# Routing of all batches first, placing per share, the shared expert eight steps behind, tile loops written out

### What is the reference?

```python
logits = x @ gate_w.T                        # 4096 tokens x 8 experts
keys = logits + beta                         # the two largest keys choose the experts
weight_k = sigmoid(logits)[chosen_k]
y_e = (silu(x @ gate_proj_w[e]) * (x @ up_proj_w[e])) @ down_proj_w[e]       # 128 -> 256 -> 128
out = sum_k weight_k * y_chosen_k
out = out + (silu(x @ shared_gate_w) * (x @ shared_up_w)) @ shared_down_w    # every token
```

### Which lines change?

One routine for each engine now does norming, turning, logits, placing and shared expert of the first mixture, in steps. The placing of a share stands whole in the step in which its last logits are copied out (step 7 and step 11), ahead of the shared expert's products of the later steps. The shared expert's matmuls up run eight steps behind the batch's first step. The logits have one PSUM bank in place of two. Sigmoid and the weights move behind the shared expert. GpSimd scatters three tiles of the first share before its last rsqrts. TensorE now waits for `experts_ready` of each share at that share's first tile. The loops of the tile stage (and the queue's loops of its loads and stores) are written out, for both mixtures. The second mixture's rank counts share one bank, and the rows made in DRAM are no longer shared by the mixtures.

```diff
+        PLACE_LAG = 4
+        UP_LAG = 8
+        def front_vector(v, gated):
...
+            for s in range(BATCH + UP_LAG + 2):
+                if s < BATCH:
+                    gated(s)
+                    branch[s] = moments(v, s * TPB, (s + 1) * TPB, eps=rms_eps)
+                if 0 <= s - 1 < BATCH:
...
+                    fresh[b] = moments(v, b * TPB, (b + 1) * TPB)
+                if 0 <= s - PLACE_LAG < BATCH:
+                    logits_out(v, 0, s - PLACE_LAG)
+                if 0 <= s - UP_LAG - 2 < BATCH:
+                    b = s - UP_LAG - 2
+                    v.wait_ge(sg("sgs_ready"), b + 1)
+                    if b >= 2:
+                        v.wait_ge(sg("sd_done"), b - 1)
+                    nc.vector.tensor_tensor(hs[:, b % 2], sgs[:, :, :], bank[:, UP_B + 2:UP_B + 4, :],
+                                            ALU.mult).then_inc(sg("hs_ready"), 1)
+                h = places_at(0, s, PLACE_LAG)
+                if h is not None:
+                    v.wait_ge(sg("lg_out"), SHARES[0].b[h + 1])
+                    place0_keys(v, h)
+                    for step in PLACING:
+                        step(v, 0, h)
+            asked_of["memory"] = (branch, fresh)
+            v.wait_ge(sg("pr_ready"), 1)
+            for h in range(SHARES[0].n):
+                weights(v, 0, h)
...
+        def front_tensor(pe):
+            pe.wait_ge(sg("experts_in"), 32)
+            pe.wait_ge(sg("o_gated"), TPB)
+            for s in range(2, BATCH + UP_LAG + 3):
+                if 0 <= s - 3 < BATCH:
+                    b = s - 3
+                    pe.wait_ge(sg("xb_ready"), b + 1)
+                    if b >= 1:
+                        pe.wait_ge(sg("lg_out"), b)
+                    logits(pe, 0, b, L0B)
+                if 0 <= s - 2 < BATCH:
...
+                    turn(pe, 0, b)
+                if 0 <= s - UP_LAG - 3 < BATCH:
+                    b = s - UP_LAG - 3
+                    pe.wait_ge(sg("hs_ready"), b + 2)
...
+                    i.then_inc(sg("sd_done"), 1)
+                h = places_at(0, s, PLACE_LAG)
+                if h is not None:
+                    rank(pe, 0, h)
+                if 0 <= s - UP_LAG < BATCH:
+                    b = s - UP_LAG
+                    pe.wait_ge(sg("o_gated"), GROUPS * TPB)
+                    for c in range(4):
+                        if c == 0 and b >= 1:
+                            pe.wait_ge(sg("sgs_ready"), b)
+                        if c == 2:
+                            pe.wait_ge(sg("hs_ready"), b + 1)
+                        i = nc.tensor.matmul(bank[:, UP_B + c, :], experts_up[:, EXPERTS, c * P:(c + 1) * P],
+                                             xt_all[:, b * SEQ:(b + 1) * SEQ], start=True, stop=True)
+                    i.then_inc(sg("su_done"), 1)
+
+        def front_gpsimd(pool):
+
+            for s in range(BATCH + 1):
+                flow_gpsimd(s, False)
+                if s == BATCH - 1:
+                    scatter_tiles(pool, 0, 0, SHARES[0].t[0], SHARES[0].t[0] + 3, [rows, rows])
+            scatter_tiles(pool, 0, 0, SHARES[0].t[0] + 3, SHARES[0].t[1], [rows, rows])
+            for h in range(1, SHARES[0].n):
+                scatter_tiles(pool, 0, h, SHARES[0].t[h], SHARES[0].t[h + 1], [rows, rows])
...
-        def tiles_on(eng, slot):
-
-            for m in range(ROUND):
-                slot(m, m, 0)
-            with eng.Fori(1, SLOTS // ROUND) as r:
-                for m in range(ROUND):
-                    slot(r * ROUND + m, m, r)
-            for m in range(LAG):
-                slot(SLOTS + m, m, SLOTS // ROUND)
+        def tiles_on(slot):
+
+            for s in range(SLOTS + LAG):
+                slot(s, s % ROUND, s // ROUND)
```

ScalarE's routine, which ends with the Sigmoid:

```diff
+        def front_scalar(act):
+            branch, fresh = asked_of["memory"]
+            for s in range(BATCH + UP_LAG + 4):
...
+                if 0 <= s - UP_LAG - 1 < BATCH:
+                    b = s - UP_LAG - 1
+                    act.wait_ge(sg("su_done"), b + 1)
+                    act.wait_ge(sg("hs_ready"), b + 1)
+                    nc.scalar.activation(sgs[:, :, :], bank[:, UP_B:UP_B + 2, :], ACT.Silu).then_inc(sg("sgs_ready"), 1)
+                if 0 <= s - UP_LAG - 4 < BATCH:
...
+            act.wait_ge(sg("lg_out"), BATCH)
+            nc.scalar.activation(pr[:, :, :], lg[:, :, :], ACT.Sigmoid).then_inc(sg("pr_ready"), 1)
```

More of the change, by code:

```diff
@@ L29, with __init__, batches, of_slot @@
 EXPERTS, MID = 8, 256
[L30 to L35, removed]
+class Shares:
+    def __init__(self, *batches):
+        self.n = len(batches)
+        self.b = [sum(batches[:h]) for h in range(self.n + 1)]
+        self.t = [b * TPB for b in self.b]
+        self.tiles = [n * TPB for n in batches]
+        self.slots = [2 * n * TPB + EXPERTS for n in batches]
+        self.at = [sum(self.slots[:h]) for h in range(self.n + 1)]
+    def batches(self, h):
+        return range(self.b[h], self.b[h + 1])
+    def of_slot(self, s):
+        return next(h for h in range(self.n) if s < self.at[h + 1])
+SHARES = (Shares(4, 4), Shares(4, 4))
+SLOTS = SHARES[0].at[-1]
+ROW_SLOTS = [max(sh.slots[h] for sh in SHARES if h < sh.n) for h in range(max(sh.n for sh in SHARES))]
+SHARE_SLOTS = SHARES[0].slots + SHARES[1].slots
+MAX_SLOTS = max(SHARE_SLOTS)
 STATE = 16
@@ new lines, in front_tensor @@
+        def front_tensor(pe):
+            pe.wait_ge(sg("experts_in"), 32)
+            pe.wait_ge(sg("o_gated"), TPB)
+            for s in range(2, BATCH + UP_LAG + 3):
+                if 0 <= s - 3 < BATCH:
+                    b = s - 3
+                    pe.wait_ge(sg("xb_ready"), b + 1)
+                    if b >= 1:
+                        pe.wait_ge(sg("lg_out"), b)
+                    logits(pe, 0, b, L0B)
+                if 0 <= s - 2 < BATCH:
+                    b = s - 2
+                    pe.wait_ge(sg("xa_ready"), b + 1)
+                    if b >= 1:
+                        pe.wait_ge(sg("xb_ready"), b)
+                    turn(pe, 0, b)
+                if 0 <= s - UP_LAG - 3 < BATCH:
+                    b = s - UP_LAG - 3
+                    pe.wait_ge(sg("hs_ready"), b + 2)
+                    if b >= 1:
+                        pe.wait_ge(sg("acc_ready"), b)
+                    for j in range(TPB):
+                        for m in range(2):
+                            i = nc.tensor.matmul(bank[:, DOWN_B, j * P:(j + 1) * P], hs[:, b % 2, m, j * P:(j + 1) * P],
+                                                 experts_down[:, EXPERTS, m, :], start=(m == 0), stop=(m == 1))
+                    i.then_inc(sg("sd_done"), 1)
[13 more added lines that the diff above has]
+                    i.then_inc(sg("su_done"), 1)
@@ L922, in route_slot_vector @@
             if s < BATCH:
-                lead(s)
+                lead1(s)
             if s >= ROUTE_LAG:
                 b = s - ROUTE_LAG
[L926 to L932, removed]
@@ L934, in route_slot_scalar @@
-        def route_slot_scalar(act, n, s, asked, share):
+                logits_out(v, 1, b)
+                h = places_at(1, s, ROUTE_LAG)
+                if h is not None:
+                    v.wait_ge(sg("lg_out"), BATCH + b + 1)
+                    place1(v, h)
+        def route_slot_scalar(act, s, asked, share):
             if s < BATCH:
                 act.wait_ge(sg("rstd_ready"), asked)
-                layer_norm(rows_of[n], xres, s, twice=(n == 1)).then_inc(sg("xa_ready" if n == 0 else "rows_normed"), 1)
+                layer_norm(rows1, xres, s, twice=True).then_inc(sg("rows_normed"), 1)
@@ L939, in route_slot_scalar @@
             if 1 <= s <= BATCH:
                 b = s - 1
[L941 to L946, removed]
+                act.wait_ge(sg("xa_turned"), BATCH + b + 1)
+                if b >= 2:
+                    act.wait_ge(sg("lg_done"), BATCH + b - 1)
@@ L947, in route_slot_scalar @@
+                nc.scalar.activation(turned(1, b), bank[:, T0 + b % 2, :], ACT.Identity).then_inc(sg("xb_ready"), 1)
+                h = places_at(1, s, ROUTE_LAG)
+                if h is not None:
+                    share(h)
                 if b == BATCH - 1:
-                    share(1)
+                    share(SHARES[1].n - 1)
         def rank(pe, n, h):
-            pe.wait_ge(sg("hot_ready"), n * 2 + h + 1)
+            pe.wait_ge(sg("hot_ready"), shares_before(n, h) + 1)
+            sh = SHARES[n]
@@ L953, in rank @@
             for k, w in enumerate(("before", "ones")):
-                i = nc.tensor.matmul(bank[:, 6 + k, SHARE_T[h] * EXPERTS:SHARE_T[h + 1] * EXPERTS], par(w),
-                                     hot[2][:, SHARE_T[h]:SHARE_T[h + 1], :].rearrange("p t e -> p (t e)"),
-                                     start=True, stop=True)
+                i = nc.tensor.matmul(ranked(n, slice(sh.t[h], sh.t[h + 1]), k), par(w),
+                                     hot[2][:, sh.t[h]:sh.t[h + 1], :], start=True, stop=True)
@@ L957, in rank, with turn, logits @@
```

(132 more changed lines are left out.)

205 lines of the change are left out of this document (80 added, 125 removed).

### Where does the old version spend its time?

One profiled execution on the slowest core, in us unless ns is written; L12 is line 12 of the kernel. 1 busy time (PEld: TensorE's weight loads), 2 busy tenths in 40 slices (PEclk: granted clock), 3 DMA queues, 4 the chain that ended last, 5 costly groups with the idle time before them and its releaser, 6 DMA issues.

```text
span 1147.4 us, 16001 instructions
## 1 busy us (share of the span) xinstructions
PE 775.6 (68%) x3624; PEld 433.4 (38%) x3625; DVE 739.6 (64%) x2071; ACT 550.0 (48%) x1273; POOL 558.7 (49%) x615
## 2 busy tenths in 40 slices
PE   3573888558779999146548888888834209999900
PEld 3322555354546666122213233333314205666600
DVE  5667888766323333669559999999969643333363
ACT  1251111662235555247666666666645315555563
POOL 2102433342773072577217667666756477217164
PEclk9795555659979999668859999999975558999955
DMA  9300000000133242410000000000000013324222
GB/s 341 95 1 0 2 0 1 0 1 14 54 106 112 74 126 85 149 30 23 0 1 0 1 0 1 0 0 0 0 0 0 24 53 119 101 82 126 76 76 80
DMA packets 69854, 56.02 MB, mean 49 GB/s; under 512 B 5680, under 2 KB 65072, under 8 KB 69168
## 3 DMA queue, kind: packets, MB, share of 16 engines
q1 hardware_dynamic: 61328, 35.18, 10.3%
q0 software_dynamic: 8192, 16.79, 5.2%
q10 hardware_dynamic: 288, 3.54, 0.7%
HBM read 29.27 MB, written 26.21 MB: 48 GB/s over the span
## 4 chain that ended last, share of the span: by engine, by line
PE 36%; POOL 20%; DVE 18%; issue 15%; ACT 5%; DMA 3%; DVEq 0%; POOLq 0%; SPq 0%; ACTq 0%
PE bank L1220 12%; PE bank L1238 6%; POOL big L1091 5%; POOL sorted_rows L1078 5%; DVE scratch L1545 4%; POOL scratch L1618 4%; PE bank L1230 3%; POOL rstd L186 3%; DVE scratch L1571 2%; PE bank L1636 2%; PE bank L1215 2%; DVE st L157 2%; ACT big L870 2%; PE bank L349 1%; PE bank L343 1%
## 5 line engine op out<-in xcount | busy, mean ns | idle before, releaser
L1618 POOL TENSOR_TENSOR scratch<-scratch 128x512 f32<-128x512 f32 x128 | 162.5, 1270 | 111.8 <-DVE scratch L1545 109.2
L1091 POOL DMA_INDIRECT big<-made_rows,row_of x128 | 125.7, 982 | 181.5 <-DMA made_rows<-scratch 140.6
L1274 DVE TENSOR_TENSOR scratch<-scratch,bank 128x256 f32<-128x256 f32 x160 | 67.4, 421 | 207.2 <-ACT scratch L1256 207.2
L1636 PE MATMUL bank<-scratch,pk 128*128 128x512 f32 x256 | 149.5, 667 | 34.7 <-POOL scratch L1618 24.7
L1220 PE MATMUL bank<-experts_up,scratch 128*128 x320 | 168.8, 610 | 0.0
L1078 POOL DMA_INDIRECT sorted_rows<-big,row_of x128 | 123.6, 966 | 80.3 <-issue 37.8
L1545 DVE TENSOR_TENSOR_SCAN scratch<-bank,scratch 128x512 f32<-128x512 f32 x128 | 155.7, 1217 | 0.4
L186 POOL TENSOR_TENSOR rstd<-var,pow_c 128x4 f32<-128x4 f32 x72 | 77.8, 1081 | 80.5 <-DVE var L169 44.8
L1256 ACT ACTIVATE scratch<-bank 128x256 f32<-128x256 f32 x160 | 61.3, 383 | 97.7 <-PE bank L1220 97.6
L1594 ACT ACTIVATE scratch<-bank 128x512 f32<-128x512 f32 x128 | 76.2, 595 | 63.0 <-POOL scratch L1618 61.8
L1238 PE MATMUL bank<-experts_down,scratch 128*128 x640 | 98.8, 277 | 0.2
(11 more groups left out here) (259 smaller groups left out, 1463.8 us busy)
## 6 DMA issues: line engine op xcount, KB each, us to landing
scratch<-sorted_rows SPq DMA_DIRECT2D x40, 256.0 KB
made_rows<-scratch SPq DMA_DIRECT2D x40, 256.0 KB, 2.2
sorted_rows<-zeros SPq DMA_DIRECT2D x2, 2560.0 KB, 25.2
experts_up<-up ACTq DMA_DIRECT2D x1, 2304.0 KB, 10.6
xres<-x SPq DMA_DIRECT2D x4, 512.0 KB, 9.0
sorted_rows<-big,row_of POOLq DMA_INDIRECT x128, 2.2
big<-made_rows,row_of POOLq DMA_INDIRECT x128, 2.6
experts_up<-up SPq DMA_DIRECT2D x1, 2048.0 KB, 8.3
```

The lines of the kernel that those rows point to most:

```text
L1091: nc.gpsimd.indirect_dma_start(dst[k][:, t, :], None, made_d[n][h][:, :], bass.IndirectOffsetOnAxis(ap=row_of[:, k, t:t + 1], axis=0)).the ...
L1618: nc.gpsimd.tensor_tensor(yc[:, s % 4], sta[:, s % 2], cs[:, s % 2], ALU.mult).then_inc(sg("yc_ready"), 1)
L1636: nc.tensor.matmul(bank[:, Y_B, :], ident, yc[:, s % 4], start=(s == 0), stop=(s == STATE - 1)).then_inc(sg("y_summed"), 1)
```

### How long did it take before?

| what | us |
|---|---|
| time, median of 3 (1147.18 to 1149.78) | 1149.75 |
| the profiled execution: its time | 1149.17 |
| the profiled execution: its span | 1147.4 |
| window 200 to 325, shared expert up, PE L1115, x64 | 31.1 busy, 630 ns each |
| window 200 to 325, shared expert down, PE L1124, x128 | 15.7 busy, 276 ns each |
| shared expert, gated product on DVE, L1166: starts of three batches | 295.10, 301.17, 307.24 |
| last matmul group of the shared expert, PE L1124 | 308.52, lasting 2.05 |
| ScalarE, table load ahead of Silu, after the Sigmoid | 1.28 |
| scatter, POOL L1078, one indirect DMA in the sequence | 0.96, and 0.30 of issue |
| first tile of the second mixture, PE L1215 | 948.67 |

### Did it help?

Slower: a run takes 0.67% more time than it did.

The changed kernel took 1156.13 us (median of 4 runs, 1155.69 to 1157.64), the kernel before beside it 1148.47 us: 1.0067 of its time, 95% interval 1.0051 to 1.0084. It is slower by 7.7 us, 0.7%; some 20 us less had been forecast.

A forecast was written before the change was run, and what follows sets the result against it. The end was taken to be set by the first mixture's front, with TensorE becoming its limit, and both mixtures' TensorE-limited tile stages: 1149.75 - 5 (front) - 15 (loop turns) = 1130 us, between 1120 and 1140.

The forecast's parts named there:

- The first scatter: Front of the first mixture: with placing done at once, it starts near 257, some 20 us earlier, rows in near 303.
- the 20 us gained there: Front: TensorE becomes the limit, so of the 20 us earlier start the other 15 us bring nothing.
- The shared expert: Front, TensorE: 31.1 + 15.7 = 47 us of work with 10 us of stalls, ending near 317.
- The placing of the first share: Front, VectorE: holds the logits copy and single bank to about 259; first matmuls up start near 261, not 257.5.
- that of the second: Front, VectorE: placing of share 1 holds another product by 5 to 8 us.
- A clock that does not drop in an idle stretch: Front, ahead of the first tile: brings 1 to 2 us more, for 5 us in all.
- Sigmoid, two table loads and the weights: End of the front, behind the shared expert: about 4 us ahead of the first tile's product.
- Ten turns of the loop: Tile stages, five turns in each of two mixtures: 10 x 1.55 = 15 us go away, all on the chain.
- The way named for a slower kernel: Tile stages: written-out code fetched late, 0.15 us more for each of 160 tiles, 24 us, 1154 us; slower 0.04.

### Why was the prediction wrong?

The main cause of the measured outcome is the order of the new front of the first mixture, which loses more than the earlier scatter and the written-out loops win. Two things in it hold TensorE: VectorE does the whole placing of a share (10 us and more) ahead of work that TensorE waits for, and the shared expert's result has one PSUM bank where it had two. With the tile loops alone written out, the kernel took 1133.2 us; the rest of the change made it 1156.1 us. From the first share's last logits to the first tile's product it was 92.1 us, for 78.4 before; with both of these mended it was 60.0 us. The scatter was no longer what the first tile waited for; TensorE had not finished the shared expert.

- The first scatter was to start near 257 with its rows in near 303. It started at 257.42, and the first load of sorted rows was issued at 301.0. This step held, and so did the claim that the 20 us gained there bring little, as TensorE becomes the limit.
- The shared expert was to end near 317, by 47 us of matmuls and 10 us of stalls from a start near 261 (these add up to 318). This is the step that failed: its last matmuls ended at 335.7. Of the 18 us missing, the start (262.9) was 2 us late. The largest term was put at nothing: with one bank for the result, each matmul down waits until ScalarE has read the last result, behind the Silu that waits for the matmuls up, 10.0 us of idle TensorE in seven waits. The kernel before had two banks there, and the step from two to one was not priced; a second bank alone brought the kernel from 1156.1 to 1138.9 us. The matmuls took 6 us more than 47: the 47 hold one group at the lower clock (5.2 us, the first), but here TensorE's granted clock fell again, to 0.5 (1.2 GHz) between 292 and 301, after VectorE's second placing had left it idle for 5.7 us, and once more, briefly, near 273 behind two short waits. Half a group up took 3.78 us for 1.88, the next down 3.75 for 2.02, the next group up 4.88 for 3.67 and the second group 5.37 for 3.67. The matmuls of logits, turning and ranks that run in between took another 2 us. The other stalls were 8.0 us where 10 had been allowed. 2 + 10 + 6 + 2 - 2 = 18 us.
- The placing of the first share was to delay the first matmuls up by 3.5 us, that of the second to hold a product by 5 to 8 us. The second hold came so: TensorE waited 5.7 us. The first was too low: TensorE waited 8.4 us behind it, and with each placing cut in two, so that the next step's work comes in between, the first matmuls up came 7.2 us sooner, counted from the first share's last logits, and the first tile 21.7 us sooner; the kernel took 1134.5 us. That run also let GpSimd's last rsqrts go ahead of the scatter, which may be worth 2 to 4 us of this.
- A clock that does not drop in an idle stretch was to bring 1 to 2 us. The sign was wrong for the front: the idle stretch moved from behind the shared expert, where the wait was for data, to within it, and the mean clock of the front fell from 0.97 to 0.84. The tile stage itself did keep the clock (mean 0.99 for 0.97).
- Sigmoid, two table loads and the weights were to hold the first tile's product for about 4 us. TensorE waited 2.46 us: only one table load (1.28 us) and the Sigmoid stand ahead of it, the second load comes behind.
- Ten turns of the loop were to give 15 us. The term was right: loops alone took 7.4 and 7.8 us off the tile stages. What failed is that it would arrive whole: the stages of the changed kernel were 4.5 and 4.0 us shorter. The diff also moved the first load of the second share behind a store, which the prediction did not price; TensorE then waited 2.5 us for rows at tile 40 and ran at a lower clock for two tiles (0.60 between 406 and 409), so that 5.11 us lay between two tiles' Silus for 1.63. Put ahead of the store, that load gave back 4.4 and 4.3 us in the two stages.
- The way named for a slower kernel, code not fetched in time, did not happen: tiles of written-out code follow by 1.63 us. The kernel was slower by a way not named.

With the load in front, two banks and the placings cut, all in the changed kernel, it takes 1116.1 us, 32.8 us less than before. So the idea of the change was sound: the new order, so mended, is worth 17 us over loops alone (1133.2 to 1116.1), and three details of it had undone that. How much of the 17 us is the earlier scatter and how much the shared expert's shorter steps (5.22 us for 6.07) no run isolates.

Not settled: the stretch between the two tile stages was 2.1 us longer than before (490.0 for 487.9) and 487.1 to 490.1 in the other kernels. There the median length of one group of matmuls of the state-space part differed (786 for 692 ns), so the clock has a share in it, but no run isolates it. Why the clock fell near 273 in the changed kernel, and not in the one with two banks, which had the same waits there, is open too.

### What carries over to other kernels?

When work moves off the critical path, price what takes its place by following one step of it through each engine's order: a PSUM bank that is written again in every step needs its reader ahead of whatever waits for the writer, or a second bank. When a rewrite takes banks away, count them for every user, not only for the one that the change is about. A serial block of small operations (10 us of placing here) put whole into a pipelined order delays everything behind it, and the matmuls behind the idle stretch can run at the lower clock too; cut at the point where it waits for another engine, it cost TensorE waits of 1.3 us and less. When loops are written out, check at each seam that loads still stand ahead of stores.

### What did the runs show of the hardware?

A turn of a hardware loop, with 16 tiles in its body on three engines, cost the chain 1.9 us (28.06 for 26.1 us from one round to the next), spread over about three tiles. Written out, the loops gave back 7.4 and 7.8 us per stage, and 16.4 us in all for ten turns. The Trainium skill (Advanced Engine Details and Errata, Control Flow Timing) gives some 51 ns for a branch that is always taken and 108 ns for one with a comparison. A turn costs this chain over ten times as much, so by an estimate from that page's figures the branch itself is the smaller part; no run here times a branch alone.

Straight-line code of 80 tiles on three engines, beside DMA traffic of up to 126 GB/s (mean of one slice of the page), showed no stop: tiles follow by 1.63 us.

A held step cost more than its wait: without one wait of 8.4 us and one of 5.7 us of TensorE, together 14.1 us, the first tile came 21.7 us sooner. Of the rest about 6.5 us were matmuls at the lower clock (1.2 GHz), which came in part behind the wait of 5.7 us: for 10 us after it, a half group took 3.78 us for 1.88 and a down 3.75 for 2.02.
